# Four of eight head pairs of an output projection in three f16 terms instead of f32

## The chip, the cores and the metric

The kernel runs on one core of a Trainium2 chip. The core has TensorE (PE: matmuls; PEld is its weight load), VectorE (DVE), ScalarE (ACT), GpSimd (POOL) and SyncE (SP), which run their own instruction streams in order and wait for each other by semaphores. TensorE writes PSUM; VectorE and ScalarE read it. The metric is the device time of one execution in microseconds, as a median of runs.

## What is computed

A block of three layers over 2048 tokens of 128 features: half a mixture of experts, attention, half a mixture of experts, each on the layer norm of its input and added to it. The change touches the attention alone:

```python
def proj(W, bias):                       # W: 128 x 1024, 16 heads of 64
    y = jnp.tanh(states @ W + bias)
    return y.reshape(b, s, h, d).transpose(0, 2, 1, 3)
q, k, v = (proj(Wq, bq), proj(Wk, bk), proj(Wv, bv))
alpha = jnp.einsum('bhqd,bhkd->bhqk', q, k) / jnp.sqrt(jnp.float32(d))
alpha = jax.nn.softmax(jnp.where(causal, alpha, jnp.finfo(jnp.float32).min), axis=-1)
ctx = jnp.einsum('bhqk,bhkd->bhqd', alpha, v)
ctx = ctx.transpose(0, 2, 1, 3).reshape(b, s, h * d)      # 512 x 1024 per batch
return jnp.tanh(ctx @ Wo + bo)                            # Wo: 1024 x 128
```

with b = 4 batches of s = 512 tokens. Inputs and results are f32.

## The kernel before

The kernel runs a first expert phase (`experts(0)` on every engine), the attention stage, a tail in which the last batch is finished and routed, and a second expert phase (`experts(1)`). Each engine's program is written out by hand in its own block; the order of a program is the order of its text, and there is no scheduler.

The attention stage goes over 32 head pairs i = 8b + r (batch b, pair r of the batch) in a software pipeline: `step(b, r)` exists once per engine, and works on several pairs at once. In step i

- TensorE projects keys and queries of pair i (`kq`, L872, f16 weights in a high and a low part), makes the scores of pair i - 1 (`scores`, L895 and L902), the first head's context of pair i - 2 (`context`, L934 to L936, into the bank `cx`), the values of pair i (`v`, L882), turns the context of pair i - 3 into the bank `tT` (`context_t`, L674), and makes the second head's context of pair i - 2;
- ScalarE takes tanh and exp of what TensorE made, writes the high f16 part of the values (`v_high`, L590), and at the end of its step copies `tT` to `CT[:, (r - 3) % 8, :]` (`copy_ct`, L610, f32);
- VectorE casts the softmax numerators `Pf` to f16 `Ph` (`p_high`, L1411), divides the two heads' contexts of pair i - 2 by their sums (`normalise`, L1421 and L1425, which writes `cn`), and subtracts the low parts `Pl` (`p_low`, L1416). `Pf`, `Tv` of odd pairs lie in `Wf`, the weights' tensor, behind whose first three quarters the f32 output weights stay;
- GpSimd subtracts the low part of the values `Vl` and of a third of the numerators `Pl` (L417).

The order of VectorE's step is `p_high` 0, `normalise` of head 0, `p_high` 1, `normalise` of head 1, `p_low` 1, in some steps `p_high` 2 (in the others, listed in `LOADED`, ScalarE does it), `p_low` 2. `between` holds what is put ahead of a step: layer norm statistics and scaling of the next groups, the residual add, the routing of a batch that is done.

`context(c, u, 0)` waits for all low parts of pair c, `context(c, u, 1)` for `ctxn` of its first head, which `normalise` raises. Before TensorE writes `tT` it calls `tt_free(t)`, which waits until ScalarE has copied pair t - 1. In step r = 3 of batches 1 to 3 (`SHADOW`) TensorE makes the output projection of the batch before, eight f32 matmuls of 128x512 (`project_out`, L951), into `tT`; in the next step it turns the result (`turn_out`). For the last batch `project_out` runs in the tail, in three pieces, into `pj0`.

In the first expert phase VectorE also prepares the weights: `largest` finds the largest magnitude, `scale_weights` makes a power of two from it, and in the rounds e = 0 to 5 `fold_last` and `split_weights` turn 512 columns of Wq, Wk, Wv each into f16 parts `WH` and `WL`, ahead of the round's `outputs(e)`. Wo is not among them. In VectorE's tail the last `normalise` is followed by `weigh`, `place`, `low_n` and `hot`, the routing of batch 2, and then by `add_out`, the residual add of batch 3.

Of the kernel before, what the change touches and what calls it, by code (L numbers as in the profile page):

```python
# [37 lines left out]
P = 128  # L38
# [3 lines left out]
NG = NT // GT  # L42
# [27 lines left out]
LATE, SPLITS = 5, 6  # L70
LOADED = {NPAIR * b + r - 1 for b, r in ((0, 2), (0, 3), (0, 4), (1, 0), (1, 1), (1, 2), (1, 4), (1, 5), (1, 6), (2, 0), (2, 1), (2, 2),
# [23 lines left out]
def macaron(nc, x_d, wq, bq, wk, bk, wv, bv, wo, bo, gate_w, w1, b1, w2, b2, out):  # L95
    ctx = ExitStack()
    with ctx:
        def sb(name, shape, dt):
            return ctx.enter_context(nc.sbuf_tensor(name, shape, dt))
# [4 lines left out]
        def sem(name):  # L104
# [82 lines left out]
        amc = sb("amc", [P, 4], F32)  # L187
# [13 lines left out]
        CT = sb("CT", [P, NPAIR, GN], F32)  # L201

# [24 lines left out]
            xm_ready order_ready spot_ready hot_ready xn_half n_hi n_lo part_in part_ps amax_part passed onesf_set amax amax_row amax_one amax_all wscale w_split w_ready  # L227
# [118 lines left out]
        def _(pool):  # L346
# [63 lines left out]
            for u in range(2):  # L410
                pool.memset(Vh[u][:, :, :, HD:HD + 1], 1.0)
# [64 lines left out]
        def _(act):  # L476
# [131 lines left out]
            def copy_ct(t, r):  # L608
                act.wait_ge(S["ct_ps"], t + 1)
                act.activation(CT[:, r, :], tT[:], ACT.Copy).then_inc(S["ct_ready"], 1)  # L610

            def out_tanh(b, ps):
                act.wait_ge(S["wo_ps"], b + 1)
                act.activation(yT[:], ps[:], ACT.Tanh, bias=RT[:, BO_COL:BO_COL + 1]).then_inc(S["yt"], 1)
# [46 lines left out]
        def _(pe):  # L661
# [194 lines left out]
            TERMS = ((0, 0), (1, 0), (0, 1))  # L856

# [80 lines left out]

            def tt_free(t):
                pe.wait_ge(S["ct_ready"], t + 1)  # L940

# [60 lines left out]
            pe.wait_ge(S["w_split"], SPLITS)  # L1002
# [62 lines left out]
        def _(dve):  # L1065
# [115 lines left out]
            def experts(phase, between=None):  # L1181
# [83 lines left out]
                def split_weights(e):  # L1265
                    part = slice(512 * e, 512 * e + 512)
                    dve.wait_ge(S["w_folded"], e + 1)
                    dve.tensor_scalar(WH[:, part], Wf[:, part], am[:, 4:5], None, ALU.mult).then_inc(S["w_ready"], 1)
                    dve.wait_ge(S["w_ready"], e + 1)
                    dve.scalar_tensor_tensor(WL[:, part], Wf[:, part], am[:, 4:5], WH[:, part], ALU.mult,  # L1270
                                             ALU.subtract).then_inc(S["w_split"], 1)
# [21 lines left out]
                for e in range(E):  # L1293
                    if e + 2 < E and not (phase and e == 1):
                        tokens(e + 2)
                    if phase and e == 0:
                        tokens(3)
                    if e == 0 and between:
                        between()
                    if phase == 0:  # L1300
                        if e < SPLITS:
                            fold_last(e)
                            split_weights(e)
                        if e == 4:
                            where()
                    outputs(e)
                    if e + 4 < E:
                        normalise_rows(e + 4)

            def scale_weights(s):  # L1310
                dve.wait_ge(S["amax_all"], 1)
                s.done(dve.tensor_scalar(am[:, 2:3], cx[:, TOP:TOP + 1], 1e-30, None, ALU.max))
                s.done(dve.tensor_scalar(am[:, 3:4].bitcast(U32), am[:, 2:3].bitcast(U32), 0x7F800000, None, ALU.bitwise_and))
                s.done(dve.reciprocal(am[:, 6:7], am[:, 3:4]))
                s.done(dve.tensor_scalar(am[:, 4:5], am[:, 6:7], 2.0 ** 13, None, ALU.mult))
                s.done(dve.tensor_scalar(am[:, 5:6], am[:, 3:4], 2.0 ** -13, None, ALU.mult))
                s.end()
# [46 lines left out]
            def largest():  # L1364
# [5 lines left out]
                for k in range(3):  # L1370
                    last = dve.tensor_reduce(amc[:, k:k + 1], Wf[:, 1024 * k:1024 * k + 1024], X_AXIS, ALU.max, apply_absolute_value=True)
# [5 lines left out]
            s = Steps(dve, S["wscale"], 0, 5)  # L1377
# [39 lines left out]

            def normalise(c, u, h, bank=cx):
# [9 lines left out]
            def step(b, r, score=True, mix=True, between=None):  # L1428
# [114 lines left out]
```

## Time and profile before

| | us |
|---|---|
| median of 3 runs (432.76 to 434.9) | 432.78 |
| the profiled execution | 435.66 |
| its span in the trace | 433.9 |
| PE busy | 393.4 (91%) |
| PEld busy | 298.0 (69%) |
| DVE busy | 310.7 (72%) |
| ACT busy | 262.2 (60%) |
| POOL busy | 203.9 (47%) |

The times in rows count from the start of the span. The first expert phase ends near 83 us, the attention stage runs from there to about 349, the tail to about 386. Busy shares are averages over these stages, which have different limits; what ends a wait is read from the stage itself. A row of the timeline gives start and length of one instruction, or of several like it in a row (x16). Matmuls are pipelined: the distance of their starts tells their rate, not their lengths. An f32 matmul stands as two records.

### The profile page before, as it was taken

What the parts mean: (1) busy time and instruction counts of PE and PEld (TensorE: products, weight loads), DVE (VectorE), ACT (ScalarE), POOL (GpSimd) and SP (SyncE); (2) the same over time, 40 slices, a digit from 0 to 9 for tenths busy, and PEclk for the clock granted to TensorE, in tenths of its full rate; (3) what the DMA queues carried; (4) which work ended last, traced back from release to release, by engine and by line L of the source; (5) the groups of instructions that cost most, each with busy time, mean ns of one, the idle gap of its engine ahead of it and who ended that gap; (6) DMA issues with size and microseconds to landing.
All of it is one profiled execution on the core that took longest, in us unless ns stands there. A gap on an engine that the chain in (4) does not pass through costs nothing.

```text
span 433.9 us, 11254 instructions
## 1 busy us (share of the span) xinstructions
PE 393.4 (91%) x4538; PEld 298.0 (69%) x4538; DVE 310.7 (72%) x828; ACT 262.2 (60%) x416; POOL 203.9 (47%) x172
## 2 busy tenths in 40 slices
PE   1889799688999999999999999999998989799992
PEld 0856577446788877688887687888686875557671
DVE  7787777628978897399888499877589797544321
ACT  5803554138888887588897388888387761134450
POOL 5485144346344563265463167645157560431456
PEclk9999999959999999999999999999999999989997
DMA  7953742126000000000000000000000010116521
GB/s 246 372 203 85 212 125 94 38 80 241 2 3 2 4 2 2 2 26 3 2 2 4 0 27 14 10 8 2 2 27 8 14 40 2 44 56 178 184 91 38
DMA packets 26252, 27.03 MB, mean 62 GB/s; under 512 B 2768, under 2 KB 21663, under 8 KB 25928
## 3 DMA queue, kind: packets, MB, share of 16 engines
q1 hardware_dynamic: 23766, 22.02, 16.2%
q0 software_dynamic: 2304, 4.25, 3.0%
q8 instruction: 36, 0.59, 0.5%
q14 instruction: 16, 0.13, 0.1%
q10 hardware_dynamic: 130, 0.04, 0.0%
HBM read 18.30 MB, written 9.58 MB: 64 GB/s over the span
## 4 chain that ended last, share of the span: by engine, by line
PE 73%; DVE 16%; issue 4%; ACT 2%; DMA 2%; POOL 1%; POOLq 0%; DVEq 0%; SPq 0%; ACTq 0%
PE sc L902 10%; PE pj L872 8%; PE sc L744 7%; PE pj L753 6%; DVE Pl L1416 5%; PE tT L951 5%; PE cx L934 5%; PE cx L936 4%; PE cx L935 4%; PE pj L882 4%; PE tT L674 4%; DVE Ph L1411 3%; PE pj L902 2%; PE pj L951 2%; PE sc L895 2%
## 5 line engine op out<-in xcount | busy, mean ns | idle before, releaser
L902 PE MATMUL sc<-Tq,Tk 64*128 64x128 f32 (+2 forms) x640 | 78.6, 345 | 0.0
L934 PE MATMUL cx<-Vh,Ph 128*128 128x65 f16 x630 | 64.8, 196 | 6.5 <-DVE cn L1425 3.0
L902 PEld LDWEIGHTS sc<-Tq,Tk 64*128 64x128 f32 x640 | 62.3, 187 | 11.6
L934 PEld LDWEIGHTS cx<-Vh,Ph 128*128 128x128 f16 x630 | 57.7, 98 | 12.6 <-DVE cn L1425 5.2
L935 PE MATMUL cx<-Vl,Ph 128*128 128x64 f16 x630 | 64.5, 194 | 0.0
L936 PE MATMUL cx<-Vh,Pl 128*128 128x65 f16 x630 | 64.3, 194 | 0.0
L1411 DVE CAST Ph<-Pf 128x1024 f16<-128x1024 f32 (+1 forms) x42 | 47.3, 1126 | 16.5 <-ACT Pf L598 16.5
L935 PEld LDWEIGHTS cx<-Vl,Ph 128*128 128x128 f16 x630 | 58.1, 99 | 0.6 <-issue 0.3
L936 PEld LDWEIGHTS cx<-Vh,Pl 128*128 128x128 f16 x630 | 58.3, 98 | 0.0
L511 ACT ACTIVATE hT<-sc,RT 128x320 f32<-128x320 f32 x64 | 33.7, 527 | 31.8 <-PE sc L744 31.2
L417 POOL TENSOR_TENSOR Vl<-Tv,Vh 128x512 f16<-128x512 f32 x16 | 19.4, 1214 | 59.6 <-ACT Vh L590 59.6
L417 POOL TENSOR_TENSOR Pl<-Pf,Ph 128x1024 f16<-128x1024 f32 x16 | 34.1, 2133 | 21.0 <-DVE Ph L1411 21.0
L417 POOL TENSOR_TENSOR Pl<-Wf,Ph 128x1024 f16<-128x1024 f32 x16 | 35.7, 2232 | 13.3 <-DVE Ph L1411 13.3
L598 ACT ACTIVATE Wf<-sc,pshift 128x1024 f32<-128x1024 f32 x32 | 35.7, 1115 | 9.8 <-PE sc L902 7.1
L598 ACT ACTIVATE Pf<-sc,pshift 128x1024 f32<-128x1024 f32 x32 | 35.5, 1114 | 7.9 <-PE sc L902 5.3
L744 PE MATMUL sc<-xeT,W 128*128 128x320 f32 x128 | 37.2, 434 | 3.1 <-issue 2.3
L1411 DVE CAST Ph<-Wf 128x1024 f16<-128x1024 f32 (+1 forms) x37 | 35.5, 959 | 5.3 <-ACT Wf L598 5.3
L902 PE MATMUL pj<-Tq,Tk 64*128 64x128 f32 x256 | 38.8, 272 | 0.0
L417 POOL TENSOR_TENSOR Vl<-Wf,Vh 128x512 f16<-128x512 f32 x16 | 21.4, 1338 | 34.9 <-ACT Vh L590 34.8
L753 PE MATMUL pj<-hT,W 128*128 128x320 f32 x128 | 36.8, 433 | 0.0
L576 ACT ACTIVATE Tk<-pj,am 128x512 f32<-128x512 f32 x32 | 22.0, 687 | 22.2 <-PE pj L872 22.2
L902 PEld LDWEIGHTS pj<-Tq,Tk 64*128 64x128 f32 x256 | 33.5, 188 | 0.0
(254 smaller groups left out, 1009.5 us busy)
## 6 DMA issues: line engine op xcount, KB each, us to landing
W<-in_L_ffn_w SPq DMA_DIRECT2D x32, 256.0 KB, 3.0
disp<-empty SPq DMA_DIRECT2D x2, 1320.0 KB, 7.8
XE<-disp SPq DMA_DIRECT2D x18, 132.0 KB, 2.4
X<-xmid SPq DMA_DIRECT2D x4, 256.0 KB, 3.2
out<-X SPq DMA_DIRECT2D x4, 256.0 KB, 2.3
XR<-disp SPq DMA_DIRECT2D x18, 33.0 KB, 2.2
X<-in_L_attn_states SPq DMA_DIRECT2D x2, 256.0 KB, 3.2
X<-in_L_attn_states SPq DMA_DIRECT2D x1, 512.0 KB, 5.2
```

Of the source, the lines that this page charges most:

```text
L417: pool.tensor_tensor(dst, src, hi, ALU.subtract).then_inc(done, 1)
L511: act.activation(hT[e % 2][:, ft, :], hbank[ft][:, 0:CAP], ACT.Relu, bias=RT[:, B1_COL + k:B1_COL + k + 1]).then_inc(S["h_ready"], 1)
L598: act.activation(Pf[u][:, :, at], source, ACT.Exp, scale=0.125, bias=pshift[:]).then_inc(S["exp_done"], 1)
L744: mm(hbank[ft][:, 0:CAP], W1[e % 2][:, P * ft:P * ft + P], xeT[e % 2][:], start=True, stop=True).then_inc(S["h_ps"], 1)
L753: last = mm((pj0, pj1)[e % 2][:, 0:CAP], W2[e % 2][:, ft, :], hT[e % 2][:, ft, :], start=ft == 0, stop=ft == FT - 1)
L872: last = mm(ps[:], wpart(w, wl, r), (XL if xl else XH)[:, bass.ds(GN * b, GN)], start=t == 0, stop=t == 2)
L902: m = mm(score_bank(h, c)[:, o + x:o + y], Tk[u][half(h), q:q + P], Tq[u][half(h), q + x:q + y], start=False, stop=last and (c, h) != (2, 0))
L934: mm(bank[:, o:o + HD + 1], Ph[u][:, h, a:a + P], Vh[u][:, kt, h, :], start=kt == 0, stop=False)
L935: mm(bank[:, o:o + HD], Ph[u][:, h, a:a + P], Vl[u][:, kt, h, :], start=False, stop=False)
L936: last = mm(bank[:, o:o + HD + 1], Pl[u][:, h, a:a + P], Vh[u][:, kt, h, :], start=False, stop=kt == qt)
L951: last = mm(ps[:], Wf[:, 3072 + P * r:3072 + P * r + P], CT[:, r, :], start=r == 0, stop=r == NPAIR - 1)
L1411: dve.tensor_copy(Ph[u][:, :, at], Pf[u][:, :, at]).then_inc(S["p_hi_last" if c == 2 else "p_hi"], 1)
```

## The change

Of each batch, the contexts of the pairs r = 0, 4, 5, 7 (`HALF`) are no longer kept in f32: ScalarE's copy writes them as f16 into the first half of their place in `CT` (`CT16[:, r, 0, :]`), and VectorE subtracts that from `tT` into the second half (`low_ct`). `project_out` then makes three f16 matmuls for such a pair (high weights with high context, low with high, high with low) in place of the f32 one. The other four pairs stay in f32. For the three terms Wo gets f16 parts as well: the search for the largest magnitude takes in Wo (one more reduction), Wo is split in two pieces in the rounds 5 and 6 of the first expert phase, and its f32 form is scaled in place in round 6. The scale is undone in the last tanh of ScalarE; the ones in the sum column of `Vh` become 2^-10, which scales the contexts. `tt_free` also waits for the subtractions of all earlier pairs.

```diff
+HALF = (0, 4, 5, 7)
+TERMS = ((0, 0), (1, 0), (0, 1))
...
+        CT16 = CT[:].rearrange("p r n -> p (r n)").bitcast(F16).rearrange("p (r k n) -> p r k n", r=NPAIR, k=2)
...
-                act.activation(CT[:, r, :], tT[:], ACT.Copy).then_inc(S["ct_ready"], 1)
+                dst = CT16[:, r, 0, :] if r in HALF else CT[:, r, :]
+                act.activation(dst, tT[:], ACT.Copy).then_inc(S["ct_ready"], 1)
...
             def tt_free(t):
                 pe.wait_ge(S["ct_ready"], t + 1)
+                if t > 0:
+                    pe.wait_ge(S["ct_low"], lows_before(t))
...
                 for r in range(first, end):
-                    last = mm(ps[:], Wf[:, 3072 + P * r:3072 + P * r + P], CT[:, r, :], start=r == 0, stop=r == NPAIR - 1)
+                    at = slice(3072 + P * r, 3072 + P * r + P)
+                    if r not in HALF:
+                        last = mm(ps[:], Wf[:, at], CT[:, r, :], start=r == 0, stop=r == NPAIR - 1)
+                        continue
+                    for k, (wl, cl) in enumerate(TERMS):
+                        last = mm(ps[:], (WL if wl else WH)[:, at], CT16[:, r, cl, :], start=r == 0 and k == 0,
+                                  stop=r == NPAIR - 1 and k == 2)
...
+                        if e < SPLITS + 1:
                             split_weights(e)
+                        if e == SPLITS - 1:
+                            split_weights(SPLITS + 1)
+                        if e == SPLITS:
+                            dve.wait_ge(S["w_split"], SPLITS + 2)
+                            dve.tensor_scalar(Wf[:, 3072:4096], Wf[:, 3072:4096], am[:, 4:5], None, ALU.mult).then_inc(S["wo_scaled"], 1)
...
+            def low_ct(t):
+                r = t % NPAIR
+                if r in HALF:
+                    dve.wait_ge(S["ct_ready"], t + 2)
+                    dve.tensor_tensor(CT16[:, r, 1, :], tT[:], CT16[:, r, 0, :], ALU.subtract).then_inc(S["ct_low"], 1)
...
                 if mix:
                     normalise(i - 2, u, 1)
+                if i >= 3:
+                    low_ct(i - 3)
                 if score:
                     p_low(i - 1, 1 - u, 1)
...
             normalise_part()
+            low_ct(NPAIR * NG - 2)
             normalise(NPAIR * NG - 1, 1, 0)
             normalise(NPAIR * NG - 1, 1, 1, sc[0])
+            low_ct(NPAIR * NG - 1)
             weigh(s, NS + NG - 2, GT * (NG - 2), 0, GT)
```

TensorE at the projection of the first batch, between `kq` and the scores of step 11; before:

```order
L872 MATMUL pj0<-XH,WH 128x512
L872 MATMUL pj0<-XH,WL 128x512
L872 MATMUL pj0<-XL,WH 128x512
L951 MATMUL tT<-CT,Wf 128x512 x8
L895 MATMUL sc<-maskn,identb 128x128 x6
```

and now:

```order
L875 MATMUL pj0<-XL,WH 128x512
L963 MATMUL tT<-CT,WH 128x512
L963 MATMUL tT<-CT,WL 128x512
L963 MATMUL tT<-CT,WH 128x512
L960 MATMUL tT<-CT,Wf 128x512 x3
L963 MATMUL tT<-CT,WH 128x512
L963 MATMUL tT<-CT,WL 128x512
L963 MATMUL tT<-CT,WH 128x512 x2
L963 MATMUL tT<-CT,WL 128x512
L963 MATMUL tT<-CT,WH 128x512
L960 MATMUL tT<-CT,Wf 128x512
```

The eight f32 matmuls have become four f32 and twelve f16 ones (the last three, for pair 7, stand behind these rows); the place is the same.

VectorE in step 15, from the second `normalise` on; `Pl0`, `Ph0` are the numerators' parts of even pairs. Before:

```order
L1411 CAST Ph0<-Pf0 128x2x512
L1421 RECIPROCAL rden1<-cx 128x4
L1425 TENSOR_TENSOR cn1<-cx,rden1 128x4x64
L1416 TENSOR_TENSOR Pl0<-Pf0,Ph0 128x2x512
L1411 CAST Ph0<-Pf0 128x2x256
L1416 TENSOR_TENSOR Pl0<-Pf0,Ph0 128x2x256
```

and now:

```order
L1434 CAST Ph0<-Pf0 128x2x512
L1450 RECIPROCAL rden1<-cx 128x4
L1454 TENSOR_TENSOR cn1<-cx,rden1 128x4x64
L1445 TENSOR_TENSOR CT<-tT,CT 128x512
L1439 TENSOR_TENSOR Pl0<-Pf0,Ph0 128x2x512
L1434 CAST Ph0<-Pf0 128x2x256
L1439 TENSOR_TENSOR Pl0<-Pf0,Ph0 128x2x256
```

The subtraction of pair 12 stands ahead of the rest of pair 14's low parts.

VectorE in the tail, from the last `normalise` on. Before:

```order
L1421 RECIPROCAL rden1<-sc 128x4
L1425 TENSOR_TENSOR cn1<-sc,rden1 128x4x64
L1123 TENSOR_TENSOR bases<-ebase,mask 128x32
L1125 TENSOR_REDUCE se<-el 128x4
L1126 RECIPROCAL pr<-se 128x4
```

and now:

```order
L1450 RECIPROCAL rden1<-sc 128x4
L1454 TENSOR_TENSOR cn1<-sc,rden1 128x4x64
L1445 TENSOR_TENSOR CT<-tT,CT 128x512
L1137 TENSOR_TENSOR bases<-ebase,mask 128x32
L1139 TENSOR_REDUCE se<-el 128x4
```

The subtraction of pair 31 stands between the last `cn` and the whole routing of batch 2, which ends with the rows `Pf0<-order,spot` and `Wf<-order,spot` ahead of the residual add.

## Rows read from the trace of the kernel before

**Rows 1.** The page, part 4: shares of the chain that ended last, by engine.

```profile
PE 73%; DVE 16%; issue 4%; ACT 2%; DMA 2%; POOL 1%; POOLq 0%; DVEq 0%; SPq 0%; ACTq 0%
```

**Rows 2.** Timeline of TensorE, 168.9 to 177.3: start us, us, engine, line, tiles, shape, xcount.

```profile
168.98 0.38 PE L872 MATMUL pj<-XH,WH 128*128 128x512 f16 x1
...
170.28 7.03 PE L951 MATMUL tT<-CT,Wf 128*128 128x512 f32 x16
177.15 0.33 PE L895 MATMUL sc<-maskn,identb 128*128 128x128 bf16 x3
```

**Rows 3.** VectorE's groups by line and form: xcount, then busy us, mean ns.

```profile
L1270 DVE SCALAR_TENSOR_TENSOR WL<-Wf,am,WH 128x512 f16<-128x512 f32 x6 | 4.5, 751 | 0.2
...
L1371 DVE TENSOR_REDUCE amc<-Wf 128x1 f32<-128x1024 f32 x3 | 3.5, 1203 | 0.0
...
L1400 DVE TENSOR_TENSOR XL<-tT,XH 128x512 f16<-128x512 f32 x4 | 2.8, 689 | 1.3 <-ACT XH L539 1.2
...
L1268 DVE TENSOR_SCALAR WH<-Wf,am 128x512 f16<-128x512 f32 x6 | 2.9, 486 | 0.2
```

**Rows 4.** Timeline of step 3, GpSimd and VectorE; brackets: idle before, ended by.

```profile
119.49 1.13 POOL L417 TENSOR_TENSOR Vl<-Wf,Vh 128x512 f16<-128x512 f32 x1 [2.09 <-ACT Vh L590]
119.55 1.61 DVE L1416 TENSOR_TENSOR Pl<-Pf,Ph 128x512 f16<-128x512 f32 x1
```

**Rows 5.** Timeline of step 15, VectorE and GpSimd, and TensorE in step 16.

```profile
214.99 0.42 DVE L1411 CAST Ph<-Pf 128x512 f16<-128x512 f32 x1
215.44 0.69 DVE L1416 TENSOR_TENSOR Pl<-Pf,Ph 128x512 f16<-128x512 f32 x1
...
215.69 1.42 POOL L417 TENSOR_TENSOR Vl<-Wf,Vh 128x512 f16<-128x512 f32 x1 [2.85 <-ACT Vh L590]
...
217.13 0.20 PE L934 MATMUL cx<-Vh,Ph 128*128 128x65 f16 x1
```

**Rows 6.** Timeline of steps 16 and 12: first cn, GpSimd, second context block.

```profile
218.54 0.42 DVE L1425 TENSOR_TENSOR cn<-cx,rden 128x256 f32<-128x256 f32 x1
...
220.83 1.80 DVE L1416 TENSOR_TENSOR Pl<-Wf,Ph 128x1024 f16<-128x1024 f32 x1
...
218.99 2.56 POOL L417 TENSOR_TENSOR Pl<-Wf,Ph 128x1024 f16<-128x1024 f32 x1
...
219.16 0.19 PE L934 MATMUL cx<-Vh,Ph 128*128 128x65 f16 x1
...
189.18 0.42 DVE L1425 TENSOR_TENSOR cn<-cx,rden 128x256 f32<-128x256 f32 x1
...
189.72 0.19 PE L934 MATMUL cx<-Vh,Ph 128*128 128x65 f16 x1
```

**Rows 7.** Timeline of steps 10 and 18: second cn, and the projection in step 19.

```profile
169.59 0.42 DVE L1425 TENSOR_TENSOR cn<-cx,rden 128x256 f32<-128x256 f32 x1
...
236.21 0.42 DVE L1425 TENSOR_TENSOR cn<-cx,rden 128x256 f32<-128x256 f32 x1
...
237.71 0.68 PE L951 MATMUL tT<-CT,Wf 128*128 128x512 f32 x1
```

**Rows 8.** Timeline of the tail, 365 to 372: VectorE, then ScalarE.

```profile
365.42 0.18 DVE L1123 TENSOR_TENSOR bases<-ebase,mask 128x32 f32<-128x32 f32 x1
...
368.82 0.94 DVE L1165 TENSOR_SCALAR Wf<-order,spot 128x320 f16<-128x320 f16 x4
371.20 0.69 DVE L1450 TENSOR_TENSOR X<-X,tT 128x512 f32<-128x512 f32 x1 [1.44 <-PE tT L959]
...
367.96 0.60 ACT L610 ACTIVATE CT<-tT 128x512 f32<-128x512 f32 x1 [3.41 <-PE tT L674]
```

**Rows 9.** Timeline of VectorE in the first expert phase, rounds 5 and 7.

```profile
73.90 0.61 DVE L1252 SCALAR_TENSOR_TENSOR Y<-cx,XE 128x128 f32<-128x128 f32 x2 [1.32 <-PE cx L768]
...
80.29 0.61 DVE L1233 TENSOR_SCALAR Pl<-cx,XE 128x128 f16<-128x128 f32 x2 [2.23 <-DMA xmid<-YR,XR]
```

**Rows 10.** Stretch in the tail: us, busy us (instructions) per engine; clock; DMA; GB/s.

```profile
355.90:359.40 3.50, 3.48 (x38) 2.56 (x36) 2.85 (x6) 1.11 (x2) 1.72 (x1) 0.51 0.03 9
```

More of the change, by code:

```diff
@@ L186, in macaron @@
         am = sb("am", [P, 8], F32)
-        amc = sb("amc", [P, 4], F32)
+        amc = sb("amc", [P, 5], F32)
         onesf = sb("onesf", [1, P], F32)
@@ L226, in macaron @@
             cleared mean_ready centred xn_tile first_ready late_ready here_ready y_hi y_lo late_ps late_added
-            xm_ready order_ready spot_ready hot_ready xn_half n_hi n_lo part_in part_ps amax_part passed onesf_set amax amax_row amax_one amax_all wscale w_split w_ready
+            xm_ready order_ready spot_ready hot_ready xn_half n_hi n_lo part_in part_ps amax_part passed onesf_set amax amax_row amax_one amax_all wscale wo_scaled ct_low w_split w_ready
             q_ps k_ps v_ps tq tk tv v_hi v_lo
@@ L410, in _ @@
             for u in range(2):
-                pool.memset(Vh[u][:, :, :, HD:HD + 1], 1.0)
+                pool.memset(Vh[u][:, :, :, HD:HD + 1], 2.0 ** -10)
             pool.iota(first[:], [[1, GN]], base=0, channel_multiplier=0,
@@ L609, in copy_ct @@
                 act.wait_ge(S["ct_ps"], t + 1)
-                act.activation(CT[:, r, :], tT[:], ACT.Copy).then_inc(S["ct_ready"], 1)
+                dst = CT16[:, r, 0, :] if r in HALF else CT[:, r, :]
+                act.activation(dst, tT[:], ACT.Copy).then_inc(S["ct_ready"], 1)
             def out_tanh(b, ps):
                 act.wait_ge(S["wo_ps"], b + 1)
-                act.activation(yT[:], ps[:], ACT.Tanh, bias=RT[:, BO_COL:BO_COL + 1]).then_inc(S["yt"], 1)
+                act.activation(yT[:], ps[:], ACT.Tanh, bias=RT[:, BO_COL:BO_COL + 1], scale=am[:, 7:8]).then_inc(S["yt"], 1)
             def step(b, r, project=True, score=True, turn=True, between=None):
@@ L854, in wpart @@
                 return (WL if lowpart else WH)[:, 1024 * w + P * r:1024 * w + P * r + P]
-            TERMS = ((0, 0), (1, 0), (0, 1))
             def kq(i, b, r):
@@ L937, in context @@
                 last.then_inc(S["ctx_ps"], 1)
+            lows_before = lambda t: len(HALF) * (t // NPAIR) + sum(r < t % NPAIR for r in HALF)
             def tt_free(t):
                 pe.wait_ge(S["ct_ready"], t + 1)
+                if t > 0:
+                    pe.wait_ge(S["ct_low"], lows_before(t))
             def context_t(t, u):
@@ L1000, in step @@
                     context(i - 2, u, 1)
-            pe.wait_ge(S["w_split"], SPLITS)
+            pe.wait_ge(S["w_split"], SPLITS + 2)
+            pe.wait_ge(S["wo_scaled"], 1)
             for r in range(NPAIR):
@@ L1266, in split_weights @@
                     part = slice(512 * e, 512 * e + 512)
-                    dve.wait_ge(S["w_folded"], e + 1)
+                    if e < SPLITS:
+                        dve.wait_ge(S["w_folded"], e + 1)
                     dve.tensor_scalar(WH[:, part], Wf[:, part], am[:, 4:5], None, ALU.mult).then_inc(S["w_ready"], 1)
-                    dve.wait_ge(S["w_ready"], e + 1)
+                    cnt["w"] = cnt.get("w", 0) + 1
+                    dve.wait_ge(S["w_ready"], cnt["w"])
                     dve.scalar_tensor_tensor(WL[:, part], Wf[:, part], am[:, 4:5], WH[:, part], ALU.mult,
@@ L1316, in scale_weights @@
                 s.done(dve.tensor_scalar(am[:, 5:6], am[:, 3:4], 2.0 ** -13, None, ALU.mult))
+                s.done(dve.tensor_scalar(am[:, 7:8], am[:, 3:4], 2.0 ** -23, None, ALU.mult))
                 s.end()
@@ L1369, in largest @@
                 dve.wait_ge(S["bias_in"], 48)
-                for k in range(3):
-                    last = dve.tensor_reduce(amc[:, k:k + 1], Wf[:, 1024 * k:1024 * k + 1024], X_AXIS, ALU.max, apply_absolute_value=True)
+                for k in (0, 1, 2, 4):
+                    last = dve.tensor_reduce(amc[:, k:k + 1], Wf[:, 1024 * min(k, 3):1024 * min(k, 3) + 1024], X_AXIS, ALU.max, apply_absolute_value=True)
                 last.then_inc(S["amax_part"], 1)
@@ L1376, in _ @@
             dve.memset(xa[:, :, LAST:P], 1.0).then_inc(S["xa_one"], 1)
-            s = Steps(dve, S["wscale"], 0, 5)
+            s = Steps(dve, S["wscale"], 0, 6)
             experts(0, lambda: scale_weights(s))
```

## The prediction

> **What bounds the kernel now.** I read the chain of work that ended last, then the pair steps of the attention stage on all engines side by side, then the two ends of that stage. The chain is three quarters TensorE and 16% VectorE [rows 1]: in most pair steps TensorE is never idle, and in some it waits for VectorE. So a shorter projection on TensorE counts at once, but work added to VectorE counts wherever VectorE is the one that comes last. Of a pair step i (0 to 31, batch i // 8, r = i % 8) the reader must see three meetings: the first context block of TensorE waits for both `Pl` of VectorE; the second one waits for the first `cn`; and GpSimd's `Vl` starts in the middle of VectorE's `Pl` series.
>
> **What TensorE gains.** An f32 projection of one pair is two records. Sixteen of them take 177.15 - 170.28 = 6.87 us, 0.43 each and 0.86 a pair; the six f16 matmuls of the same 512 columns just ahead take 170.28 - 168.98 = 1.30 us, 0.217 each [rows 2]. Three f16 terms are 0.65, so a pair saves 0.21 and the four pairs of a batch 0.83. Four projections: -3.3 us at most, three of them inside the attention stage (steps 11, 19, 27) and one in its tail.
>
> **What VectorE gets.** Sixteen subtractions, PSUM minus SBUF, 128x512 to f16: the same form as `XL<-tT,XH`, 0.69 us [rows 3]; 11 us in all. ScalarE's copy keeps its columns and only changes its output type: I cost it at nothing. Pair t is subtracted in step t + 3, behind the second `cn` and ahead of both `Pl`, that is in steps 3, 7, 8, 10, 11, 15, 16, 18, 19, 23, 24, 26, 27, 31, 32 and behind the last `cn`. The copy that it needs has ended by then in all but the last, so the price is that of what stands behind it.
>
> *A plain step, 15.* VectorE runs `Pl` (1024 columns), CAST, `Pl` (512 columns); the latter ends at 216.13, and the context block that needs it starts at 217.13: 1.00 of slack [rows 5]. The same gap, within 0.06, stands in steps 7, 8, 16, 23 and 24, and 1.44 in 11, 19 and 27. A delay of 0.6 to 0.7 would fit. But it moves the CAST to about 215.6 to 216.05, and GpSimd's `Vl` is ready at 215.69, in the middle of it. What happens then is seen in step 3: `Vl` starts at 119.49 while a `Pl` runs, and the next `Pl`, due at 119.55, takes 1.61 instead of 0.69; it ends 0.54 after `Vl` [rows 4]. In step 15 now it is the other way: `Pl` has begun at 215.44, and `Vl` takes 1.42, ending 0.98 after it [rows 5]. So I expect the order to turn over: CAST until 216.05, `Vl` until 217.03, `Pl` until 217.57. That is +1.4 for VectorE, twice the subtraction.
>
> The Trainium skill (SBUF — State Buffer, Who interferes with whom) says that VectorE and GpSimd share one port pair by exclusive lock, that a cast and a subtraction with both inputs in SBUF need it, that one with a single SBUF input doesn't, and that issue order decides who blocks. By it the new subtraction is never blocked itself, and the second `Pl` is; with a shared bandwidth instead, each such step would cost the 0.6 of rival 1.
>
> *Who pays.* Behind step 7 and step 15 VectorE goes on with statistics, CAST and the first `cn`, which ends at 218.96, 0.20 before the block that waits for it [rows 6]; VectorE has no pause up to there. +1.4 on VectorE therefore becomes about +1.25 on TensorE in step 16, and the rest in step 17, where the next group's normalisation keeps VectorE last. The subtraction of step 16 itself is free: its `Pl` takes 1.80 now, since GpSimd's `Pl` runs until 221.55 [rows 6], and a PSUM read of 0.7 fits into that wait. The same holds for 8 and 9: together +1.4 for steps 7 to 9, +1.4 for 15 to 17. In steps 11, 19 and 27 the next thing is the residual add, statistics and again the first `cn`, which ends 0.12 before its block, at 189.60 and 189.72 [rows 6] (0.11 in the two others): +1.4 each, of which a part is already lost when the turning of the output in the next step waits for the subtraction to have read `tT`. In 23 and 24 VectorE does pause afterwards, so only what exceeds 1.00 counts: +0.5 and +0.4. Step 3 sits where `Pl` is last already: +0.6. In steps 10, 18 and 26 the projection follows and VectorE has microseconds to spare. But TensorE must wait for the last low part: in step 10 `cn` ends at 170.01, the subtraction at 170.65, and the projection could have begun at 170.28: +0.4. In 18 and 26 the routing logits stand in between: `cn` ends at 236.63, the projection begins at 237.71 [rows 7], no wait. In step 31 `Pl` waits for GpSimd anyway: 0.
>
> Attention stage: +0.6 + 1.4 (7 to 9) + 1.4 (11) + 1.4 (15 to 17) + 1.4 (19) + 0.9 (23, 24) + 1.4 (27) + 0.4 (10) - 3 x 0.83 = **+6.4 us**.
>
> *The tail.* The subtraction of pair 31 stands ahead of the routing of batch 2, which runs on VectorE from 365.42 to 369.76 while TensorE and ScalarE finish the output; then VectorE waits 1.44 and adds the residual at 371.20 [rows 8]. VectorE executes in order, so that list now waits for ScalarE's copy of pair 31 (ends 368.56 now; 0.6 earlier with the shorter projections, 367.95) and for the subtraction, until 368.6. It starts 3.2 later, ends at 372.9, and the add is at 372.85: **+1.5** after what little slack follows. The bound below is 0, if the list were not on the path; above, 3.2 - 1.44 = 1.8.
>
> *The weights.* One more reduction of 1024 columns (1.2), one 128x1 step, two splits of 512 columns (0.49 + 0.75 each) and a scaling of 1024 columns, about 0.75 by its nearest row, 4.6 us [rows 3]. The reduction lies beside TensorE's second gather and the first outputs. The second split of round 5 must fit into the 1.32 that VectorE waits there; the rest of them push rounds 6 and 7, where VectorE waits 2.23 for a scatter [rows 9]. I take **+0.1**, from 0 to 0.7; if the cover were gone, all of round 5 would delay the scatter and with it the attention stage.
>
> Sum: 6.4 + 1.5 + 0.1 = **+8.0 us**. The profiled execution took 435.66, 1.76 more than its span of 433.9; the median of the runs is 432.78. I put the change on the median: **440.8 us**.
>
> **Rivals.**
> 1. *No turned order.* VectorE gets its second `Pl` in before `Vl`. Then a subtraction costs 0.6 where VectorE is last (steps 3, 7, 11, 15, 19, 27) and nothing in 23 and 24: 3.5 + 0.4 - 2.5 + 1.5 + 0.1 = +3.0, **435.8**. For it: `Vl` comes within 0.1 of the point where the CAST starts, and a slightly other timing of ScalarE decides. Against it: step 3.
> 2. *VectorE has the room (faster).* It is busy for 72% of the span only. If the first `cn` were not what the second context block waits for, and the routing list at the end were not on the path, TensorE's gain would stay: -3 x 0.83 - 0.6 = -3.1, **429.7**. It decides at a slack of 0.7 in steps 12, 16, 20 and 28 and of 3.2 in the tail; the rows show 0.12, 0.20 and 1.44.
> 3. *The clock falls too.* Early in the tail, where it had just waited for VectorE, TensorE had a granted clock of 0.51 for 3.5 us, the lower of its levels of 1.2 and 2.4 GHz [rows 10]. The tail gets 1.5 us of further waiting. One more such stretch costs half of its 3.5: +1.7, **442.5**. The Trainium skill (TensorE: Matmul & The Clock Gate, What's actually happening) has the lower level follow idleness; the waits of up to 1.4 us that I add in the steps are as long as some that stand there now without a fall.
>
> **How the numbers follow.** The forecast has a chance of 0.62, rival 1 0.18, rival 2 with everything between it and no change 0.10, rival 3 0.10. The range goes from a little under rival 1, with the bounds of the tail, to a little over rival 3: 434.6 to 443.5. About 0.5% (2.2 us) is what a measurement of this kernel can tell from no change. Rival 1 comes within it where the tail costs less: faster 0.07, same 0.11, slower 0.82.
>
> **What would show it.** In the profile of the changed kernel: L951's work in a projection at 6.0 instead of 6.87 us; sixteen subtractions of about 0.69; in steps 7, 11, 15, 19, 23, 24 and 27 a 512-column `Pl` of 1.4 to 1.6 us behind a `Vl` that no longer waits; TensorE idle before the second context block of steps 8, 12, 16, 20 and 28; in the tail the routing list starting behind a wait for ScalarE's copy, and no wait before the residual add. A `Pl` of 0.7 there speaks for rival 1; no TensorE idle time at these blocks would make the forecast wrong.

## Result and profile after

The changed kernel takes 444.74 us (median of four runs, 443.66 to 446.21) against 432.77 for the kernel before (432.32 to 434.9): the ratio is 1.0256, 95% interval 1.0224 to 1.0288. Forecast were 440.8 and a range that ends at 443.5. The direction is the forecast's, the loss of 12.0 us is 4 us larger. The profiled execution took 446.21, with a span of 444.4.

The page of the changed kernel, busy times, chain and one group (line, engine, tiles, count; busy us and mean ns; idle time before it and who ended it):

```profile
PE 393.7 (89%) x4554; PEld 297.4 (67%) x4554; DVE 327.7 (74%) x851; ACT 262.4 (59%) x416; POOL 203.6 (46%) x172
...
PE 57%; DVE 32%; issue 6%; ACT 2%; POOL 1%; DMA 1%; DVEq 0%; POOLq 0%; ACTq 0%
...
L937 PE MATMUL cx<-Vh,Ph 128*128 128x65 f16 x630 | 64.1, 195 | 13.2 <-DVE cn L1454 6.5
```

VectorE's share of the chain has doubled against [rows 1], from 16% to 32%, at TensorE's cost. The context matmuls now wait for VectorE's `cn`: the loss is waiting, not more matmul work.

Where it arises shows when the same instruction is taken in both traces: the first key matmul of a step (L872 before, L875 after).

| point | before | after | delay |
|---|---|---|---|
| step 0 | 89.62 | 91.56 | +1.9 |
| step 7 | 139.12 | 141.59 | +2.5 |
| step 11, ahead of the projection | 168.98 | 172.66 | +3.7 |
| step 12 | 183.02 | 186.33 | +3.3 |
| step 19 | 235.60 | 241.47 | +5.9 |
| step 20 | 250.73 | 255.68 | +5.0 |
| step 31 | 341.48 | 349.37 | +7.9 |
| last batch's transposes in the tail | 376.43 | 387.76 | +11.3 |
| end of the span | 433.9 | 444.4 | +10.5 |

So the first expert phase costs 1.9 here (forecast 0.1), the attention stage 7.89 - 1.94 = 5.95 (forecast 6.4), the tail 3.4 up to its transposes (forecast 1.5). The 0.8 given back behind them lies in a stretch, the second expert phase for the most part, that takes 56.7 to 58.7 us over the traces of all kernels here. The table compares single executions: that of the kernel before has the granted clock at 0.5 for 10.2 us from 86.29 on, that of the changed kernel for 3.4 from 81.62 and 10.2 from 88.44.

**TensorE.** Timeline of the projection in step 11 of the changed kernel; it answers to [rows 2]:

```profile
174.43 0.38 PE L963 MATMUL tT<-CT,WH 128*128 128x512 f16 x1 [0.32 <-DVE CT L1445]
...
175.08 2.74 PE L960 MATMUL tT<-CT,Wf 128*128 128x512 f32 x6
...
180.45 0.50 PE L898 MATMUL sc<-maskn,identb 128*128 128x128 bf16 x6
```

180.45 - 174.43 = 6.02 us where it was 6.87, and 0.32 of waiting for the last subtraction ahead of it. Both are as forecast (6.0, and 0.4).

**The turned order.** VectorE, GpSimd and TensorE in step 15, the counterpart of [rows 5]:

```profile
219.12 1.22 DVE L1439 TENSOR_TENSOR Pl<-Pf,Ph 128x1024 f16<-128x1024 f32 x1
220.26 0.42 DVE L1434 CAST Ph<-Pf 128x512 f16<-128x512 f32 x1
220.71 1.49 DVE L1439 TENSOR_TENSOR Pl<-Pf,Ph 128x512 f16<-128x512 f32 x1
...
220.36 1.30 POOL L421 TENSOR_TENSOR Vl<-Wf,Vh 128x512 f16<-128x512 f32 x1 [2.85 <-ACT Vh L594]
...
222.46 0.19 PE L937 MATMUL cx<-Vh,Ph 128*128 128x65 f16 x1 [0.58 <-DVE Pl L1439]
```

`Vl` comes during the CAST, and the second `Pl` takes 1.49 where it took 0.69; TensorE, which had 1.00 of slack here, waits 0.58. All seven steps that the forecast names (7, 11, 15, 19, 23, 24 and 27) have such a `Pl` of 1.49 to 1.50, and so has step 1, where nothing was added. VectorE's groups by form show the even pairs' `Pl`, and the subtraction beside it:

```profile
L1439 DVE TENSOR_TENSOR Pl<-Pf,Ph 128x512 f16<-128x512 f32 x16 | 17.6, 1099 | 0.3
...
L1445 DVE TENSOR_TENSOR CT<-tT,CT 128x512 f16<-128x512 f32 x16 | 10.9, 681 | 2.6 <-ACT CT L615 2.6
```

The first group had a mean of 748 ns before; sixteen of them are 5.6 us dearer. The subtraction itself has 681 ns and is never stretched. That agrees with the Trainium skill (SBUF — State Buffer, Who interferes with whom), by which an operation with one SBUF input stays clear of the port pair that VectorE shares with GpSimd, while one with two contends with a GpSimd instruction that reads SBUF.

**The first expert phase.** GpSimd's first and last scatter of round 5, VectorE's second step of the added split in round 6, and VectorE's release in round 7 ([rows 9] has that row of before):

```profile
74.30 1.32 POOL L406 DMA_INDIRECT xmid<-Y,XE  x1 [2.10 <-DVE YR L1270]
...
77.21 0.98 POOL L406 DMA_INDIRECT xmid<-YR,XR  x1 [0.30 <-issue]
...
73.95 0.75 DVE L1286 SCALAR_TENSOR_TENSOR WL<-Wf,am,WH 128x512 f16<-128x512 f32 x1
...
81.01 0.61 DVE L1247 TENSOR_SCALAR Pl<-cx,XE 128x128 f16<-128x128 f32 x2 [3.84 <-DMA xmid<-YR,XR]
```

The last scatter is issued 0.9 us earlier than before (77.21 against 78.12) and yet releases VectorE 0.7 later: 3.8 us from issue to release instead of 2.2. What moved in between stands in the DMA view (queue, kind: packets, MB, share of 16 engines). Changed kernel, stretches 78.55 to 78.75, 78.75 to 79.1 and 79.1 to 80.0:

```profile
q8 instruction: 1, 0.02, 39.9%
...
q0 software_dynamic: 30, 0.03, 31.6%
...
q0 software_dynamic: 2, 0.00, 0.3%
```

Kernel before, 79.6 to 79.99 and 79.99 to 80.1:

```profile
q0 software_dynamic: 32, 0.03, 28.6%
...
q8 instruction: 1, 0.02, 67.6%
```

A transfer of instructions, one packet of 16 KB, takes one DMA engine for 0.399 x 0.2 x 16 = 1.28 us. Before, all 32 packets of the scatter have begun ahead of it. Now it comes first, and the scatter's last two packets begin only when it is done, 0.9 us after the others. They end at 79.93, and VectorE is released 1.08 later; before, it was 0.36 after the last packet. So about half of the late release is the packets' own, and what holds up the rest is not shown.

**The tail.** ScalarE's copy of the last pair, VectorE, then TensorE and the clock from 378.6 to 385.4 (windows: us; busy us and count of PE, PEld, DVE, ACT, POOL; granted clock; DMA; GB/s); it answers to [rows 8]:

```profile
374.76 0.60 ACT L615 ACTIVATE CT<-tT 128x512 f16<-128x512 f32 x1 [2.91 <-PE tT L679]
...
375.39 0.69 DVE L1445 TENSOR_TENSOR CT<-tT,CT 128x512 f16<-128x512 f32 x1 [2.58 <-ACT CT L615]
376.00 0.18 DVE L1137 TENSOR_TENSOR bases<-ebase,mask 128x32 f32<-128x32 f32 x1
...
380.25 0.68 DVE L1481 TENSOR_TENSOR X<-X,tT 128x512 f32<-128x512 f32 x1
```

```profile
376.23 0.38 PE L963 MATMUL pj<-CT,WH 128*128 128x512 f16 x1 [1.50 <-DVE CT L1445]
...
379.62 0.42 PE L711 MATMUL pj<-Pf,XH 128*128 128x320 f16 x1 [1.06 <-DVE Pf L1179]
379.85 0.47 PE L712 MATMUL pj<-Pf,XL 128*128 128x320 f16 x1
...
387.76 0.49 PE L679 MATMUL tT<-identf,XN 128*128 128x128 f32 x3
```

```profile
378.60:385.40 6.80, 5.78 (x22) 3.72 (x22) 5.34 (x28) 0.05 (x1) 2.36 (x3) 0.50 0.14 42
```

VectorE stands 2.58 us ahead of the last subtraction, and the routing list starts behind it. The residual add comes without a wait (1.44 before). That much was forecast. Not in the sum: TensorE waits 1.50 for the subtraction and 1.06 for the list, the granted clock is at 0.5, the lower level of 1.2 GHz, for 6.8 us, the sixteen gathers follow each other at 0.27 us instead of 0.14, and the transposes start 2.4 us after their input `XN` is ready (VectorE ends it at 385.32).

### The profile page after: what moved, and what is told of

Same layout as the page of the kernel before. It is cut to its first block, busy times and chain, and to the rows that moved or that the text cites. A ratio compares the mean times of both kernels' runs of the same rounds, so it can differ in the third digit from the quotient of the medians.

```text
span 444.4 us, 11329 instructions
## 1 busy us (share of the span) xinstructions
PE 393.7 (89%) x4554; PEld 297.4 (67%) x4554; DVE 327.7 (74%) x851; ACT 262.4 (59%) x416; POOL 203.6 (46%) x172
## 4 chain that ended last, share of the span: by engine, by line
PE 57%; DVE 32%; issue 6%; ACT 2%; POOL 1%; DMA 1%; DVEq 0%; POOLq 0%; ACTq 0%
DVE Pl L1439 9%; DVE Ph L1434 8%; PE sc L905 7%; PE sc L749 7%; PE pj L758 7%; PE pj L875 5%; PE cx L937 4%; PE cx L939 3%; PE cx L938 3%; PE tT L960 2%; DVE CT L1445 2%; PE tT L679 2%; DVE cn L1454 2%; PE tT L963 2%; PE pj L885 2%
## 5 line engine op out<-in xcount | busy, mean ns | idle before, releaser
L1434 DVE CAST Ph<-Pf 128x1024 f16<-128x1024 f32 (+1 forms) x42 | 46.1, 1098 | 14.4 <-ACT Pf L602 14.4
L1439 DVE TENSOR_TENSOR Pl<-Pf,Ph 128x1024 f16<-128x1024 f32 (+1 forms) x32 | 37.4, 1183 | 0.4
```

Of the source, the lines that this page charges most:

```text
L1434: dve.tensor_copy(Ph[u][:, :, at], Pf[u][:, :, at]).then_inc(S["p_hi_last" if c == 2 else "p_hi"], 1)
L1439: dve.tensor_tensor(Pl[u][:, :, at], Pf[u][:, :, at], Ph[u][:, :, at], ALU.subtract).then_inc(S["p_lo_v"], 1)
```

## Experiments

Each kernel is compared with runs of the kernel before that were taken beside it: 432.77 us (23 runs) for the weights only, no subtraction, the last pair f32 and the fifth pair behind in all batches; 433.0 (16) for the repeated before, no scaling, the late weights and the list first; 432.93 (17) for the other four. The runs of one kernel differ by up to 4.6 us, mostly with the granted clock (0.965 to 0.995 as the mean of a run), so single profiles can differ by that much, and a difference between two of these kernels' medians (4 to 12 runs each) is sure to 1 to 2 us. Smaller differences are read from the traces.

### The parts: weights only, and no subtraction

All pairs f32 again, the weights' work kept (the wait for subtractions in `tt_free` goes too):

```diff
-HALF = (0, 4, 5, 7)
+HALF = ()
...
```

> Only the preparation of the weights is kept (the reduction over Wo, its two splits, the scaling in place, the scaled tanh); no pair is projected in f16 and nothing is subtracted. If the work beside the first expert phase is covered, as the prediction had it (+0.1), the time is that of before within 0.3: 432.9 us. Rival: the 1.9 us by which the attention stage begins later in the profile of the changed kernel come from this work: 434.7 us, and the first projection of keys starts near 91.5 in its profile instead of 89.6.

Measured: 435.27 us, ratio 1.0060 (1.0038 to 1.0082). The weights cost 2.5 us: the rival holds, at more than its 1.9. The first key matmul starts at 92.61 in its trace.

The sixteen subtractions left out; the third term multiplies the high part again, so the low parts are missing from the result (`tt_free` does not wait for them either):

```diff
-last = mm(ps[:], (WL if wl else WH)[:, at], CT16[:, r, cl, :], ...)
+last = mm(ps[:], (WL if wl else WH)[:, at], CT16[:, r, 0, :], ...)
...
-dve.tensor_tensor(CT16[:, r, 1, :], tT[:], CT16[:, r, 0, :], ALU.subtract)
```

> The changed kernel without the sixteen subtractions: the third term of the f16 pairs takes the high part once more, so the low parts of these contexts are left out of the result; TensorE's and ScalarE's work is that of the changed kernel. If the subtractions on VectorE are what makes it slower, the gain of TensorE shows: -3.1 us plus what the weights cost (0.1 to 1.9), 429.7 to 431.6 us. If the projection in f16 or its weights cost something themselves, it stays above 432.8.

Measured: 433.43 us, ratio 1.0003 (0.9979 to 1.0027), above the expected 429.7 to 431.6 and 0.6 above the 432.8 of its rival. The runs split with the granted clock: 430.29 to 431.12 at 0.978 and 0.979, 433.9 to 434.58 at 0.969. In the trace, of a run of the first kind, the projections of steps 11, 19 and 27 bring 0.84, 0.93 and 0.93 us against the trace of before (forecast 0.83), and no step from 3 on gives any of it back. So TensorE's gain is real. By the medians 1.8 of it shows beside the weights' 2.5 (433.43 against 435.27), and why the clock is lower in these runs (0.975 in the middle against 0.983) stays open. The subtractions cost 11.3 us.

### Why the weights cost 2.5 us

> The kernel before, unchanged, for a second trace of its first expert phase. In the five traces with the weights' work the last scatter of round 5 takes 3.4 to 4.0 us from issue to the release of VectorE, and a 16 KB instruction transfer runs on one of its DMA engines in that time; in the one trace of before it took 2.2 us and the instruction transfer began 0.1 us after the scatter's last packet. Theory (the weights' work moves rounds 5 and 6 so that the two transfers meet): 2.1 to 2.3 us again, attention's first matmul near 89.6 us. Rival (the meeting is chance, in before too): 3.4 us or more here as well, attention's first matmul near 91.

Measured: the scatter's release comes 2.17 us after its issue, as in the first trace, the instruction transfer starts 0.07 after the scatter's last packet has ended, and step 0 starts at 90.89 (1.3 later than in the first trace). The one run took 436.9 us, with the granted clock at 0.5 for 17.1 us from 81.16 on.

The weights' work without the scaling (all pairs f32):

```diff
 pe.wait_ge(S["w_split"], SPLITS + 2)
-pe.wait_ge(S["wo_scaled"], 1)
-dve.tensor_scalar(Wf[:, 3072:4096], Wf[:, 3072:4096], am[:, 4:5], None, ALU.mult)
-act.activation(yT[:], ps[:], ACT.Tanh, bias=..., scale=am[:, 7:8])
+act.activation(yT[:], ps[:], ACT.Tanh, bias=..., scale=2.0 ** -10)
```

> The kernel with only the weights' work (435.27 us), now without the in-place scaling of the output weights on VectorE: all eight pairs stay f32 and the tanh scales by a constant instead. In the traces with the scaling GpSimd's first scatter of round 5 takes 1.32 us where it took 1.01, so the two behind it start 0.3 us later. Theory 1 (that 0.3 us is what lets the instruction transfer get in ahead of the last scatter): the landing is back at 2.2 us and the time at 433.3. Theory 2 (the two added weight splits, which move rounds 5 and 6 by about a microsecond, do it): landing 3.4 to 4.0 us and 435.0 to 435.3.

Measured: 436.75 us, ratio 1.0074 (1.0047 to 1.0101), 1.5 over the 435.0 to 435.3 of theory 2, with a granted clock of 0.974 or less in eight of eleven runs. The scatter lands late without the scaling too, so the scaling is not the cause. Timeline of GpSimd's first scatter of round 5 and of VectorE:

```profile
75.03 1.26 POOL L406 DMA_INDIRECT xmid<-Y,XE  x1 [2.10 <-DVE YR L1267]
...
74.68 0.75 DVE L1283 SCALAR_TENSOR_TENSOR WL<-Wf,am,WH 128x512 f16<-128x512 f32 x1
...
81.53 0.61 DVE L1244 TENSOR_SCALAR Pl<-cx,XE 128x128 f16<-128x128 f32 x2 [4.00 <-DMA xmid<-YR,XR]
```

The scatter's descriptors are still stretched, to 1.26 from 0.98, now with only the split beside them, and the landing is still late. The Trainium skill (SBUF — State Buffer, Who interferes with whom) reads a DMA that VectorE holds up as one whose descriptors GpSimd has to write; these two rows agree.

The two added splits and the scaling moved out of rounds 5 and 6, behind the first attention input's low part; TensorE waits for them only ahead of the first projection:

```diff
 x_low(0)
+split_weights(SPLITS)
+split_weights(SPLITS + 1)
+dve.wait_ge(S["w_split"], SPLITS + 2)
+dve.tensor_scalar(Wf[:, 3072:4096], Wf[:, 3072:4096], am[:, 4:5], None, ALU.mult)
...
```

> The changed kernel with the two added splits and the scaling of the output weights moved out of the first expert phase to the 7 us between the first attention input's low part and the first softmax cast, in which VectorE has no work. Theory (the weights cost 2.5 us in the expert phase and nothing where VectorE waits): the scatter lands in 2.2 us, 442.2 to 442.5. Rival (the 2.5 us is the reduction over the fourth weight matrix, or is not tied to the place): 444.7.

Measured: 442.47 us, ratio 1.0222 (1.0198 to 1.0246), 2.3 less than the changed kernel, as the theory has it. Its trace has the rows of before back:

```profile
74.55 0.98 POOL L406 DMA_INDIRECT xmid<-Y,XE  x1 [2.10 <-DVE YR L1282]
...
79.29 0.61 DVE L1259 TENSOR_SCALAR Pl<-cx,XE 128x128 f16<-128x128 f32 x2 [2.24 <-DMA xmid<-YR,XR]
```

The reduction over the fourth matrix is still in this kernel, so it costs nothing that shows. Over all fourteen traces: with the splits in round 6 (nine kernels) GpSimd's first scatter takes 1.26 to 1.32 us, and the last one 3.4 to 4.0 from issue to release; without (five) 0.98 and 2.2. There is no exception on either side. The transfer goes with TensorE's program: its queue moves 36 packets in the trace of before and as many in that of the changed kernel, with 248 weight loads and matmuls between two in the mean. And against that program the scatter is late by what was stretched: the first matmul `tT<-Pl,CT` behind it starts 1.21 us after its issue in the five traces, 0.87 to 0.93 in the nine.

No run moved the instruction transfer by itself, so that the meeting accounts for the whole 2.3 us is not shown; that the work in this place does, is. The clock's share stays open too: the eleven traces that are not of the late splits, both of the kernel before among them, have 6.8 to 17.1 us at 0.5 in stretches that begin between 81 and 90 us, the three with the late splits none.

### Why the attention stage pays

The fifth pair (r = 4) behind both low parts, in all four batches:

```diff
-if i >= 3:
+if i >= 3 and r != NPAIR - 1:
     low_ct(i - 3)
 ...
     p_low(i - 1, 1 - u, 2)
+if i >= 3 and r == NPAIR - 1:
+    low_ct(i - 3)
```

> The changed kernel with the subtraction of pair r = 4 put behind both Pl of its step (steps 7, 15, 23, 31) instead of ahead of them; the same work in another order. If the cost of 1.4 us comes from the turned order of Pl and GpSimd's Vl, Pl and Vl stand as before the change in these steps, and only 0.6 of delay is left in 7 and 15 and nothing in 23: 2.1 us less than the changed kernel, 442.6. If a subtraction costs just the time that it takes, the order doesn't matter: 444.7, or a few tenths more.

Measured: 444.18 us, ratio 1.0247 (1.0212 to 1.0282): only 0.6 less than the changed kernel, which the medians cannot tell from nothing. In the trace, up to step 31 it wins 2.1, as expected. In step 31 the moved subtraction of pair 28 delays `cn`, and the clock is at its lower level just there, which it is not in the trace of the changed kernel; between them they take 1.5 back (the trace of the next kernel has the lower clock there too, without the moved subtraction, and loses 0.7):

```profile
362.20:365.60 3.40, 3.40 (x54) 3.10 (x51) 1.80 (x4) 1.12 (x2) 2.14 (x1) 0.50 0.03 11
```

So the same again for the first three batches only:

```diff
+late = r == NPAIR - 1 and b < NG - 1
-if i >= 3:
+if i >= 3 and not late:
     low_ct(i - 3)
 ...
     p_low(i - 1, 1 - u, 2)
+if late and i >= 3:
+    low_ct(i - 3)
```

> The changed kernel with the subtraction of the fifth pair (r = 4) of the first three batches behind both low parts of the softmax on VectorE in steps 7, 15 and 23; the fourth batch's, whose move cost 1.5 us around the tail in the run with all four, stays where the change has it. Theory (the price of these three steps is that GpSimd's low part of V gets in ahead of VectorE's last low part and makes it end 1.4 us later): that low part ends as before in the three steps, attention 2.1 us shorter, 442.6. Rival (the price is the subtraction's own 0.68 us in VectorE's row wherever it stands): 444.5 to 444.9.

Measured: 443.01 us, ratio 1.0230 (1.0200 to 1.0260), 1.7 less. Timeline of step 15, VectorE and GpSimd, then the group by form:

```profile
217.95 0.69 DVE L1439 TENSOR_TENSOR Pl<-Pf,Ph 128x512 f16<-128x512 f32 x1
218.56 0.68 DVE L1445 TENSOR_TENSOR CT<-tT,CT 128x512 f16<-128x512 f32 x1
...
218.20 1.42 POOL L421 TENSOR_TENSOR Vl<-Wf,Vh 128x512 f16<-128x512 f32 x1 [2.85 <-ACT Vh L594]
```

```profile
L1439 DVE TENSOR_TENSOR Pl<-Pf,Ph 128x512 f16<-128x512 f32 x16 | 14.4, 899 | 0.3
```

The order of [rows 5] is back: `Pl` 0.69, `Vl` 1.42, and the subtraction runs beside `Vl`. The group falls from 17.6 to 14.4 us, 0.8 of it in step 1, where `Pl` is not stretched in this trace. In the three steps `Pl` ends 1.40 earlier than in the changed kernel, counted from the step's start, which is the forecast's +1.4. TensorE gets 0.8, 0.8 and 0.5 of that back, and the attention stage is 2.0 shorter from step 3 on. VectorE does as many subtractions as ever: their place makes the difference, not their length alone.

### Why the tail pays more than forecast

The last pair f32:

```diff
+in_half = lambda t: t % NPAIR in HALF and t < NPAIR * NG - 1
-if r in HALF:
+if in_half(t):
```

> The changed kernel with one pair of 32, the last (31), kept in f32, so that VectorE's routing list in the tail waits for no copy. If the subtraction of that pair, with the fall of the clock behind it, makes the 3.4 us that the tail loses in the profile of the changed kernel, the time is about 441 us and no stretch at the lower clock stands at the gathers of the tail. If the waiting costs the 1.5 of the prediction and the clock falls anyway: 443.2. If the list isn't on the path: 444.7, as the changed kernel.

Measured: 441.49 us, ratio 1.0193 (1.0163 to 1.0224). Leaving out this one subtraction is worth 3.25 us. Its trace has the gathers at 0.14 us and the transposes at once behind `XN`.

The first part of the routing list, up to the spots, ahead of the last subtraction:

```diff
-low_ct(NPAIR * NG - 1)
 weigh(s, NS + NG - 2, GT * (NG - 2), 0, GT)
 place(s, GT * (NG - 2), 0, GT, near=True)
+low_ct(NPAIR * NG - 1)
```

> The changed kernel with the tail's routing chain (its first 2.0 us on VectorE, up to the spots) ahead of the last pair's subtraction instead of behind it. In the trace of the changed kernel VectorE has nothing to do for 2.5 us ahead of that subtraction, and the residual add stands ready 1.8 us before VectorE comes to it. Theory (the chain behind the subtraction is what the tail pays for, and the fall of TensorE's clock follows from the wait): residual add 1.75 us earlier, 443.0 if the clock still falls to 0.5 near 378 us, 440.5 to 441.3 if it does not. Rival (the subtraction's own 0.69 us on the way to the last projection is the price): 444.5 to 444.7.

Measured: 443.88 us, ratio 1.0239 (1.0214 to 1.0263), 0.9 less, between the theory and its rival, and too little for the medians to tell. The trace, VectorE and then TensorE:

```profile
376.03 0.69 DVE L1445 TENSOR_TENSOR CT<-tT,CT 128x512 f16<-128x512 f32 x1 [0.62 <-ACT CT L615]
...
379.24 0.69 DVE L1481 TENSOR_TENSOR X<-X,tT 128x512 f32<-128x512 f32 x1 [0.22 <-PE tT L972]
```

```profile
376.87 0.38 PE L963 MATMUL pj<-CT,WH 128*128 128x512 f16 x1 [1.50 <-DVE CT L1445]
...
386.10 0.60 PE L679 MATMUL tT<-identf,XN 128*128 128x128 f32 x4
```

From the output's tanh to the residual add it is 1.52 us again (1.43 before, 3.17 in the changed kernel): that is the forecast's +1.5. But TensorE's wait of 1.50 is still there, the clock falls at 379.21, and the transposes start 1.8 after `XN`.

Five matmuls without use into that wait:

```diff
 context_t(pairs - 1, 1)
+keep_busy(5, sc[0])
 project_out(NG - 1, pj0, 7, 8)
```

> The kernel with the routing chain ahead of the last subtraction (443.88 us), with five 128x512 bf16 matmuls (1.25 us at full clock, results unused) put on TensorE into its 1.5 us wait for that subtraction. In its trace the granted clock falls to 0.5 behind this wait, the gathers then run at 0.267 us each instead of 0.136, and the last transposes start 2.4 us after their input is ready (0.81 before). Theory (the idle wait lets the clock fall, and the fall is worth 1.6 us): gathers at 0.136, 0.8 us from the input to the transposes' copy, 442.3. Rival (the fall does not come from this wait): same as without, 443.9.

Measured: 442.84 us, ratio 1.0218 (1.0180 to 1.0256), 1.0 less again, which is within the noise: three runs took 440.89 to 441.53 at a granted clock of 0.984, three 444.16 to 445.18 at 0.967 to 0.970. TensorE and the clock in its trace:

```profile
374.55 1.24 PE L672 MATMUL sc<-lower,onesb 128*128 128x512 bf16 x5
376.22 0.38 PE L963 MATMUL pj<-CT,WH 128*128 128x512 f16 x1 [0.42 <-DVE CT L1446]
...
383.83 0.63 PE L679 MATMUL tT<-identf,XN 128*128 128x128 f32 x4
```

```profile
378.40:384.50 6.10, 6.05 (x40) 4.04 (x37) 3.84 (x20) 0.64 (x2) 3.11 (x3) 1.00 0.18 57
...
389.00:395.80 6.80, 5.60 (x20) 2.80 (x18) 3.46 (x16) 0.00 (x0) 3.83 (x4) 0.50 0.09 30
```

The wait shrinks to 0.42, the clock stays full through the gathers, and the transposes follow `XN` at once. The fall there stands in all five traces that have the wait unfilled, and in neither of the two with the five matmuls (this one and the next kernel's). So the fall there comes from this wait; by the Trainium skill (TensorE: Matmul & The Clock Gate, What's actually happening) idleness brings the lower level, and the two traces agree. The next fall, behind the router's waits, is longer in this execution: 6.8 us from 389.0, against 3.4 from 389.5 without the five matmuls. Up to the first output of the second expert phase 2.3 us are taken back, which may be why the median gains 1.0 and not the 1.6 that was expected.

### All mendings together, and only the free pairs

The late weights, the list first, the five matmuls and the fifth pair behind, in one kernel.

> All four mendings of the changed kernel in one: weights' work in VectorE's wait behind the expert phase (worth 2.3 us), routing chain ahead of the last subtraction (1.1 to 1.7), five matmuls in the wait ahead of the last projection (1.6), fifth pair's subtraction behind the low parts in steps 7, 15, 23 (2.1). If the four are separate prices they add up to 7.1 to 7.7: 437.0 to 437.6, which leaves about 4.5 us over the kernel before for the other subtractions in the attention. Rival (they share causes, the clock above all): 438.5 or more.

Measured: 437.85 us, ratio 1.0122 (1.0091 to 1.0152). That is 6.9 less than the changed kernel; the four alone add up to 2.3 + 0.9 + 1.0 + 1.7 = 5.9. Within what these differences are sure to, they are separate prices. About 5 us over the kernel before stay, 4.2 of them by the traces between steps 3 and 31, where the other subtractions stand.

Late weights, and f16 terms for pairs 5, 13, 15 and 23 only:

```diff
+FREE = (5, 13, 15, 23)
+in_half = lambda t: t in FREE
```

> Only the four pairs whose subtraction the trace of the changed kernel shows at no cost in f16 terms (pairs 5 and 13, done in steps 8 and 16 while GpSimd is at its low part, and 15 and 23, done in steps 18 and 26 in which VectorE has 8 to 9 us to spare), all others f32, weights' work behind the expert phase. Each such pair saves TensorE 0.21 us in a projection that sets the step. Theory (the saving is real and was only outweighed): 432.8 - 0.8 = 432.0. Rival (the weights' work or the waits still cost something): 432.8 to 433.5.

Measured: 431.79 us, ratio 0.9966 (0.9950 to 0.9982). It beats both kernels, by 1.1 us against the kernel before, near the theory's 0.8. In its trace steps 11, 19 and 27 win 0.21, 0.42 and 0.21 against the trace of before: 0.21 for each f16 pair in the projection. No step from 3 on loses. (The trace as a whole is 3.4 shorter; 2.5 of that lie ahead of step 3, where the trace of before has its clock at 0.5 and this one does not.)

## Why the prediction was right and where it failed

- **TensorE's gain**, 0.83 per projection: right (0.84 to 0.93 in the run without subtractions).
- **The turned order**: right in mechanism, and in size on VectorE. Step 15 was forecast as CAST, `Vl`, `Pl` with the last one 1.4 late, and in steps 7, 15 and 23 `Pl` ended 1.40 earlier when the subtraction was moved. What TensorE paid was a little less than forecast (next point). Rival 1, a plain delay, falls with it. So does rival 2: VectorE is busy for 74% of the span, yet has no room at the places that count.
- **The attention stage**, +6.4: 5.95 by the trace. Steps 7 to 9 and 15 to 17 cost 1.2 each instead of 1.4, step 3 0.60, step 31 nothing.
- **The weights**, +0.1 with 0.7 as the bound: wrong, and the first reason for the miss. They cost 2.5 alone and 2.3 in the changed kernel. The step that failed is "the rest of them push rounds 6 and 7, where VectorE waits 2.23 for a scatter". It took that wait for a cover whose end stands still. But the end belongs to a transfer; with the work under the cover GpSimd's descriptors beside it were stretched, the scatter came 0.3 us later against TensorE's round 6, and its last packets ran behind an instruction transfer instead of ahead of it. That the work in this place costs the time is shown; that it does so by this chain alone is argued.
- **The tail**, +1.5: the routing list was sized well (1.74 from tanh to add; the prediction's own instants, 372.85 against 371.20, make 1.65), but the sum left out what I had set apart as rival 3, one more fall of the clock at +1.7. Both came, and the tail cost 3.25. The argument against the fall was that waits as long stand in the kernel without one. Here three waits come one behind the other: 1.50 for the subtraction, 0.87 for the tanh, 1.06 for the list. Without the third the fall still came, and with the first filled by matmuls it did not; whether the second has a part in it is not shown.
- **The sum**: 2.3 + 5.95 + 3.25 = 11.5 of the 12.0 measured. Of the missed 3.9, 2.2 are from the weights and 1.75 from the tail, less 0.45 in the attention stage; 0.4 stay unassigned, within what these differences are sure to. The range put rival 3 in the place of the forecast and not on top of a dearer weights term, and so ended 1.2 short.

## What to carry to other kernels

Work put under a wait is free only if it leaves alone whatever ends that wait: if a transfer ends it, look at who writes its descriptors and which other transfers pass at that moment. On VectorE the place of an operation in its row can cost twice its length, when it lets GpSimd take its turn first; move it behind the contested pair before giving it up. And choose by place: the change with four of the sixteen subtractions, those that were free, gave 0.3%; with all sixteen it cost 2.6%.

## What the runs showed of the hardware

- In nine of nine traces with the splits beside the descriptors the last two packets of a small scatter began only behind one 16 KB instruction transfer, 0.5 to 1.1 us after the others, and VectorE was released 1.3 to 1.8 us later; in none of five without. From the end of the last packet to the release it was 1.08 us in the nine and 0.36 in the five.
- GpSimd's descriptors for a scatter took 1.26 to 1.32 us instead of 0.98 when they started 0.41 us before the end of the second step of a split on VectorE (two SBUF inputs, 0.75 us), in nine traces, and 1.27 to 1.36 with 0.40 to 0.50 us left of a subtraction with two SBUF inputs, in three. With 0.15 us left they took 1.00 to 1.01.
- Five unused matmuls of 0.25 us each in a wait of 1.5 us kept TensorE's granted clock at 1.00 from 378.4 to 384.5, where without them it was 0.50 for 3.4 us from 379.21 on. They did not stop the next fall, from 389.0 on, which was longer in that trace than without them (6.8 us against 3.4).
